# An LSTM stage whose 72 units run in a mixed order

## The diff under test

The units run in one list made by hand. All counts are now positions in this list, and the group's offset is a plain slice; the instructions per unit, tile sizes and rings stay. The numbers of a unit in the list are (windows, group, step, chain).

```diff
+def lstm_order():
+
+
+    one, two, three_, four = Windows(1, 1, 2), Windows(2, 2, 2), Windows(3, 2, 2), Windows(4, 4, 1)
+
+    def step(w, g, s):
+        return [(w, g, s, c) for c in range(w.chains)]
+
+    def in_turn(a, b):
+        return [x for pair in zip(a, b) for x in pair]
+
+    def behind(a, b):
+        return [a[0], a[1], b[0], a[2], b[1], a[3], b[2], b[3]]
+
+    singles = step(one, 1, 0)
+    last, begin, second = step(three_, 1, 2), step(four, 0, 0), step(four, 0, 1)
+    return (step(one, 0, 0) + step(two, 0, 0) + in_turn(step(two, 0, 1), singles[:4]) + step(three_, 0, 0)
+            + in_turn(step(three_, 0, 1), singles[4:]) + behind(step(three_, 0, 2), step(two, 1, 0))
+            + step(two, 1, 1) + step(three_, 1, 0) + step(three_, 1, 1)
+            + last[:2] + begin[:1] + last[2:3] + begin[1:2] + last[3:] + begin[2:3] + second[:2] + begin[3:]
+            + second[2:] + step(four, 0, 2) + step(four, 0, 3))
...
+        order = lstm_order()
+        at = {(w.p, g, s, c): n for n, (w, g, s, c) in enumerate(order)}
+        last_of = {(w.p, b): n for n, (w, g, s, c) in enumerate(order) if s == w.p - 1 for b in w.batches(g, c)}
+        packed = [n for n, o in enumerate(order) if o[0].p > 1]
...
+        def ready_to_pack(eng, n):
+            w, g, s, c = order[n]
+            v = packed.index(n)
+            if v >= XR:
+                eng.wait_ge(sums, packed[v - XR] + 2)
+            if s == 0:
+                eng.wait_ge(outd, max(last_of[w.p - 1, b] for b in w.batches(g, c)) + 1 + R)
...
+            def unit(n):
+                w, g, s, c = order[n]
+                pe.wait_ge(gated, n + 1)
                 if s:
-                    pe.wait_ge(outd, k - w.chains + (1 + R))
+                    pe.wait_ge(outd, at[w.p, g, s - 1, c] + 1 + R)
...
+            for n in range(len(order)):
+                unit(n)
...
+                squash(n)
                 if n:
-                    tanh_cell(*order[n - 1])
-                if n + 2 < len(order) and order[n + 2][0].p > 1:
-                    pack_high(*order[n + 2])
-            tanh_cell(*order[-1])
+                    tanh_cell(n - 1)
+                if n + 2 in packed:
+                    pack_high(n + 2)
...
+                update(n)
                 if n:
-                    output(*order[n - 1])
-            output(*order[-1])
```

More of the change, by code:

```diff
@@ L1333, with __init__ @@
 class Windows:
-    def __init__(self, p, nb, groups, before, recur_before):
+    def __init__(self, p, nb, groups):
         self.p, self.nb, self.groups = p, nb, groups
@@ L1341, in __init__, with batches @@
         self.chains = B // nb // groups
[L1342 to L1354, removed]
+    def batches(self, g, c):
+        first = g * (B // self.groups) + c * self.nb
+        return range(first, first + self.nb)
     def tokens(self, a, g, c, s):
         w = self.nb * S
-        v = a[:, bass.ds(g * (self.chains * w) + c * w, w)]
-        v = v.rearrange("q (b m) -> q b m", m=S)
+        o = g * (self.chains * w) + c * w
+        v = a[:, o:o + w].rearrange("q (b m) -> q b m", m=S)
         return v[:, :, s:s + self.p * (self.nw - 1) + 1:self.p]
@@ L1401, in cells @@
+        at = {(w.p, g, s, c): n for n, (w, g, s, c) in enumerate(order)}
+        last_of = {(w.p, b): n for n, (w, g, s, c) in enumerate(order) if s == w.p - 1 for b in w.batches(g, c)}
+        packed = [n for n, o in enumerate(order) if o[0].p > 1]
+        recurrent = [sum(o[2] > 0 for o in order[:n]) for n in range(len(order))]
+        singles = [sum(o[0].p == 1 for o in order[:n]) for n in range(len(order))]
+        def cells(n):
+            w, g, s, c = order[n]
             if w.p == 1:
-                return C1st[:, i % 2, 0:w.n]
+                return C1st[:, singles[n] % 2, 0:w.n]
@@ L1429, in unit @@
                 else:
-                    v = k - plan[1].before
+                    v = packed.index(n)
                     pe.wait_ge(staged, v + 1)
@@ L1433, in unit @@
                     xh, xl = w.shaped(xsH[:, v % XR, 0:w.n]), w.shaped(xsL[:, v % XR, 0:w.n])
-                hh, hl = w.shaped(sH[:, c % 4, 0:w.n]), w.shaped(sL[:, c % 4, 0:w.n])
                 for gate in (0, 1, 2, 3):
@@ L1437, in unit @@
                         continue
-                    bank = w.shaped(ps[4 * u + gate][:, 0:w.n])
+                    bank = w.shaped(ps[4 * (n % 2) + gate][:, 0:w.n])
                     o = ((w.p - 1) * NG + gate) * P
@@ L1442, in unit @@
                     if s:
+                        hh, hl = w.shaped(sH[:, c, 0:w.n]), w.shaped(sL[:, c, 0:w.n])
                         o += 4 * NG * P
@@ L1448, in _, with pack_low @@
             pe.sem_inc(sums, 1)
-            for w, g, i in order:
-                unit(w, g, i)
+            for n in range(len(order)):
+                unit(n)
         @block.gpsimd
         def _(pool):
[L1454 to L1458, removed]
+            def pack_low(n):
+                w, g, s, c = order[n]
+                ready_to_pack(pool, n)
+                pool.tensor_copy(w.shaped(xsL[:, packed.index(n) % XR, 0:w.n]), w.tokens(res.HL, g, c, s).bitcast(F32))\
                     .then_inc(staged, 1)
-            for w, g, i in order:
-                if w.p > 1:
-                    pack_low(w, g, i)
+            for n in packed:
+                pack_low(n)
         @block.scalar
@@ L1467, in _, with tanh_cell, squash @@
             act.sem_inc(gated, 2)
[L1469 to L1479, removed]
+            def tanh_cell(n):
+                w = order[n][0]
+                act.wait_ge(cell, n + 1)
+                act.wait_ge(outd, n + (R - 1))
+                act.activation(TC[:, n % 2, 0:w.n], cells(n), ACT.Tanh).then_inc(tcd, 1)
+            def squash(n):
+                w, g, s, c = order[n]
+                act.wait_ge(sums, n + 2)
+                act.wait_ge(outd, n + 1 + R - GR)
                 for gate in ((0, 2, 3) if not s else (0, 2, 1, 3)):
                     o = (w.p - 1) * NG + gate
-                    ins = act.activation(gates[:, k % GR, gate, 0:w.n], ps[4 * u + gate][:, 0:w.n],
+                    ins = act.activation(gates[:, n % GR, gate, 0:w.n], ps[4 * (n % 2) + gate][:, 0:w.n],
                                          ACT.Tanh if gate == 2 else ACT.Sigmoid,
@@ L1485, in squash, with pack_high @@
                 ins.then_inc(gated, 1)
[L1487 to L1491, removed]
+            def pack_high(n):
+                w, g, s, c = order[n]
+                ready_to_pack(act, n)
+                act.activation(w.shaped(xsH[:, packed.index(n) % XR, 0:w.n]), w.tokens(res.HH, g, c, s).bitcast(F32),
                                ACT.Copy).then_inc(high, 1)
-            for n, (w, g, i) in enumerate(order):
-                squash(w, g, i)
+            for n in range(len(order)):
+                squash(n)
                 if n:
-                    tanh_cell(*order[n - 1])
-                if n + 2 < len(order) and order[n + 2][0].p > 1:
-                    pack_high(*order[n + 2])
-            tanh_cell(*order[-1])
+                    tanh_cell(n - 1)
+                if n + 2 in packed:
+                    pack_high(n + 2)
+            tanh_cell(len(order) - 1)
         @block.vector
@@ L1504, in _, with update @@
             dve.sem_inc(outd, R)
[L1506 to L1509, removed]
+            def update(n):
+                w, g, s, c = order[n]
+                k = w.n
+                dve.wait_ge(gated, n + 3)
                 if not s:
-                    dve.tensor_tensor(cells(w, i), gates[:, k % GR, 0, 0:n], gates[:, k % GR, 2, 0:n],
+                    dve.tensor_tensor(cells(n), gates[:, n % GR, 0, 0:k], gates[:, n % GR, 2, 0:k],
@@ L1512, in update @@
                                       ALU.mult).then_inc(cell, 1)
                     return
-                r = w.recurrent(g, i)
-                dve.tensor_tensor(IG[:, u, 0:n], gates[:, k % GR, 0, 0:n], gates[:, k % GR, 2, 0:n],
+                dve.tensor_tensor(IG[:, n % 2, 0:k], gates[:, n % GR, 0, 0:k], gates[:, n % GR, 2, 0:k],
                                   ALU.mult).then_inc(igd, 1)
-                dve.tensor_tensor(C[:, c, 0:n], gates[:, k % GR, 1, 0:n], C[:, c, 0:n],
+                dve.tensor_tensor(C[:, c, 0:k], gates[:, n % GR, 1, 0:k], C[:, c, 0:k],
@@ L1518, in update @@
                                   ALU.mult).then_inc(fcd, 1)
[L1519 to L1527, removed]
+                dve.wait_ge(igd, recurrent[n] + 1)
@@ L1528, in output @@
+                dve.wait_ge(fcd, recurrent[n] + 1)
+                dve.tensor_tensor(C[:, c, 0:k], IG[:, n % 2, 0:k], C[:, c, 0:k], ALU.add).then_inc(cell, 1)
+            def output(n):
+                w, g, s, c = order[n]
+                k = w.n
+                dve.wait_ge(tcd, n + 1)
+                dve.tensor_tensor(hf[:, n % 2, 0:k], gates[:, n % GR, 3, 0:k], TC[:, n % 2, 0:k],
                                   ALU.mult).then_inc(hfd, 1)
```

(14 more changed lines are left out.)

## What the kernel has to compute

```python
for p in range(1, MAX_SKIP + 1):          # 1, 2, 3, 4
    nw = Tv // p
    wins = h[:, :nw * p, :].reshape(Bv * nw, p, Hd)
    last = _lstm_last(Wih[p - 1], Whh[p - 1], bih[p - 1], bhh[p - 1], wins)
    idx = jnp.arange(nw) * p + (p - 1)
    h = h.at[:, idx, :].set(last.reshape(Bv, nw, Hd))

def step(carry, x_t):                     # zero initial state
    g = x_t @ Wih.T + h @ Whh.T + bias
    i, f, gg, o = jnp.split(g, 4, axis=-1)
    c = sigmoid(f) * c + sigmoid(i) * tanh(gg)
    h = sigmoid(o) * tanh(c)
```

## Baseline

| | before |
|---|---|
| median of 3 runs | 1325.7 us |
| profiled execution: its time, its span | 1319.37 us, 1317.8 us |
| PE, ACT, DVE, POOL busy over the span | 77%, 63%, 70%, 38% |
| window 970 to 1000 us: PE, ACT, DVE busy of 30 us | 28.07, 23.22, 24.73 us |
| window 1000 to 1030 us: PE, ACT, DVE busy of 30 us | 25.07, 24.05, 24.52 us |
| first gate start to last, LSTM stage | 818.1 to 1086.4 us |

### Profiler output for the unedited kernel

How to read it: one execution, slowest core, us unless ns; L and a number is a source line. 1 busy time by engine, 2 the same in 40 slices (tenths; PEclk the granted TensorE clock), 3 DMA queues, 4 the chain that set the end, 5 groups by cost and what they waited for, 6 DMA issues and landing times. The chain is left out here.

```text
span 1317.8 us, 17659 instructions
## 1 busy us (share of the span) xinstructions
PE 1011.6 (77%) x4731; PEld 822.2 (62%) x4731; DVE 920.9 (70%) x2519; ACT 836.2 (63%) x1578; POOL 502.0 (38%) x596
## 2 busy tenths in 40 slices
PE   1795658734999999962478788998888995749996
PEld 1564337622878788751367676677887875638775
DVE  6565868894666667642577773977888777748886
ACT  3684757585888888752244443977778774636663
POOL 1254630003777777615777740021222112312221
PEclk9898875555999999976689898999999995559998
DMA  5498002102899889874233110000000000035561
GB/s 202 157 317 291 0 17 65 49 1 77 241 267 262 265 262 293 228 148 121 83 83 113 51 33 0 1 1 1 0 1 0 1 0 3 1 97 154 162 175 55
DMA packets 67800, 140.93 MB, mean 107 GB/s; under 512 B 14256, under 2 KB 43456, under 8 KB 59904
## 3 DMA queue, kind: packets, MB, share of 16 engines
q0 software_dynamic: 21616, 82.86, 22.8%
q1 hardware_dynamic: 46096, 57.04, 13.0%
HBM read 100.29 MB, written 39.58 MB: 106 GB/s over the span
## 5 line engine op out<-in xcount | busy, mean ns | idle before, releaser
L916 POOL DMA_INDIRECT e_xt<-token_rows,slot_token x156 | 161.3, 1034 | 177.3 <-POOLq L90 130.1
L1482 ACT ACTIVATE g_gates<-bank,lb 128x512 f32<-128x512 f32 (+1 forms) x252 | 141.6, 646 | 60.9 <-PE bank L262 57.3
L1000 DVE TENSOR_TENSOR e_hL<-e_hf,e_hH 128x512 fp32r<-128x512 f32 x156 | 108.1, 693 | 99.4 <-ACT e_hH L950 94.0
L1458 POOL CAST g_xsL<-HL 128x512 fp32r<-128x512 f32 (+1 forms) x56 | 48.8, 874 | 244.1 <-PE bank L262 176.1
L1157 POOL DMA_INDIRECT f_y<-slot_rows,pos x128 | 123.7, 966 | 39.0 <-issue 39.0
L946 ACT ACTIVATE e_hf<-bank,e_bias 128x512 f32<-128x512 f32 x156 | 108.0, 692 | 17.9 <-PE bank L262 7.8
L260 PE MATMUL bank<-g_xsH,lwL 128*128 128x512 f32 (+1 forms) x204 | 75.3, 369 | 19.9 <-ACT g_xsH L1491 18.1
L950 ACT ACTIVATE e_hH<-bank,e_bias 128x512 fp32r<-128x512 f32 x117 | 80.3, 686 | 0.0
L261 PE MATMUL bank<-g_xsL,lwH 128*128 128x512 f32 (+1 forms) x204 | 73.8, 362 | 0.0
L262 PE MATMUL bank<-g_xsH,lwH 128*128 128x512 f32 (+1 forms) x204 | 73.6, 361 | 0.0
L260 PE MATMUL bank<-e_hH,e_w 128*128 128x512 f32 x156 | 62.5, 400 | 12.4 <-DVE e_hL L1000 12.2
(11 more groups left out here) (369 smaller groups left out, 3338.2 us busy)
## 6 DMA issues: line engine op xcount, KB each, us to landing
e_w<-split_parts POOLq DMA_DIRECT2D x39, 1024.0 KB, 6.8
split_parts<-b_parts SPq DMA_DIRECT2D x16, 1024.0 KB, 5.0
last_w<-last_parts POOLq DMA_DIRECT2D x32, 512.0 KB, 4.8
slot_rows<-e_yt SPq DMA_DIRECT2D x39, 256.0 KB, 4.8
b_raw<-in_tosplit SPq DMA_DIRECT2D x16, 512.0 KB, 5.9
XT<-in_x_tm SPq DMA_DIRECT2D x4, 1024.0 KB, 8.0
token_rows<-d_xt SPq DMA_DIRECT2D x16, 256.0 KB, 2.3
last_parts<-e_parts SPq DMA_DIRECT2D x8, 512.0 KB, 6.6
```

Source lines behind the costliest of these rows:

```text
L916: pool.indirect_dma_start(out=xt[:, j % XR, k, :], out_offset=None, in_=xs, in_offset=bass.IndirectOffsetOnAxis(ap=res.slot_token[:, c:c + ...
L1000: dve.tensor_tensor(hL[:, c % R, :], hf[:, c % 2, :], hH[:, c % R, :].bitcast(F32), ALU.subtract).then_inc(lod, 1)
L1458: pool.tensor_copy(w.shaped(xsL[:, v % XR, 0:w.n]), w.tokens(res.HL, g, c, s).bitcast(F32))\
L1482: ins = act.activation(gates[:, k % GR, gate, 0:w.n], ps[4 * u + gate][:, 0:w.n], ACT.Tanh if gate == 2 else ACT.Sigmoid, bias=res.lb[:, o ...
```

## On the chip

The kernel now needs 1.8% more time.

The kernel after takes 1351.19 us (median of 4 runs, 1342.03 to 1353.69). Its ratio to the kernel before is 1.0179, 95% interval 1.0136 to 1.0222: of 1325.7 us that is 23.7 us more (18.0 to 29.4). The profiled execution has a span of 1350.9 us, before 1317.8 us. Each ratio compares with executions of the kernel before taken in the same session and leaves out those over 1.5% above the fastest of their kernel, so it can differ from the quotient of the medians.

What follows compares the result with a forecast made beforehand. No single LSTM engine was held full: TensorE set runs of long units, ScalarE runs of short ones, with banks and packs reaching two units ahead. 3.3 + 1 - 1.5 + 6.7 = 9.5 us more gave 1335 us, range 1325 to 1343.

Steps and rivals of the forecast that it cites:

- The rival to the other side: LSTM stage: ScalarE's backlog, not latency, makes most gaps; sixteen mixed units regain 0.80 us each, 1319 us; no separate chance.
- the mixed units: Short units between long ones: 0.66 us more each, five beside 512-column units +3.3 us; beside 340-column units about 1 us.
- fewer runs of short units: LSTM order: having fewer runs of units without recurrence was claimed to return about 1.5 us.
- the dependence near the end: Fourth length-4 chain: first step only two units ahead of its second; TensorE stands still 6.67 us, booked as 6.7.
- The run's price: Runs of short units before the change: ScalarE sets 2.84 us each, leaving 0.80 us of TensorE empty.
- The mixed price: Short unit between 512-column long ones: ScalarE takes 3.50 us, the short unit covers 2.04, leaving a 1.46 us gap.

## Review

### Why the prediction was wrong

A unit is one step of one chain, short without recurrence (9 matmuls) or long with it (24); the stretch is the time from the first gate start to the last in the LSTM stage.

The main cause of the loss, shown: short units put between long ones leave TensorE waiting for the pack, a copy of the next long unit's input that ScalarE makes behind the previous long unit's gates, and one pair of dependent steps stands too close at the end. With the eight mixed units of length 1 put back into one run, the LSTM stretch fell from 287.3 to 280.5 us; with the end put back in turn, to 278.5 us; with both, to 271.7 us, against 268.3 us before, and the time was within its uncertainty of the kernel before (1.0005). With the order kept and ScalarE's copy moved ahead of the gates where its data are long done, the stretch fell to 272.9 us; the old order with the same early copy was not run, so this doesn't split the loss exactly.

The direction and both mechanisms were forecast: a mixed order loses because banks and packed inputs reach only two units ahead, and a chain's first step two units ahead of its second makes TensorE stand still. The forecast was 9.5 us, to 1335 us, in a range up to 1343 us; a time over 1% above before had been given a chance of 0.32. The kernel took 1351.19 us, 23.7 us more by the ratio (18.0 to 29.4), of which the two traces show 19.0 us in the LSTM stretch. What differs outside it isn't tied to the order: the new code in the old order ran at 0.9984 of before, with a stage that started later still; over the eight traces, all with the same code outside this stage, its start scatters from 816.8 to 838.0 us, and behind the last gate start the kernels before and after take 231.4 and 230.3 us. The rival to the other side, that ScalarE's backlog makes the gaps and mixing returns them, didn't happen. Three terms of the sum were mis-sized, roughly as follows: the mixed units were put at 3.3 + 1 = 4.3 us and gave back 6.8 when eight of them were moved; fewer runs of short units were to return 1.5 us, and 3.4 us were lost instead; the dependence near the end was put at 6.7 us and gave back 8.8. Forecast 4.3 - 1.5 + 6.7 = 9.5 us, measured 6.8 + 3.4 + 8.8 = 19.0 us.

1. *A mixed short unit was said to cost 0.66 us more than one in a run.* The run's price, 2.84 us, was read from units whose input is packed. The eight units that were moved have length 1 and need no pack. In the trace of the kernel before they start 2.39 us apart for much of their run (844.59, 846.98, 849.37):

```profile
...
842.20 0.50 PE L260 MATMUL bank<-HH,lwL 128*128 128x512 f32 x1 [0.51 <-ACT g_gates L1482]
...
844.14 0.39 PE L262 MATMUL bank<-HH,lwH 128*128 128x512 f32 x1
844.59 0.50 PE L260 MATMUL bank<-HH,lwL 128*128 128x512 f32 x1
...
846.98 0.50 PE L260 MATMUL bank<-HH,lwL 128*128 128x512 f32 x1
...
849.37 0.50 PE L260 MATMUL bank<-HH,lwL 128*128 128x512 f32 x1
```

The mixed price was too low as well: gates, tanh and pack take 3.50 us, but from one unit's start to the next it is 3.84 us, with 0.20 us from the short unit's first matmul to the gates' start and 0.14 us from the pack's end to the next unit. Against 2.39 us the loss is 3.84 - 2.39 = 1.45 us beside 512-column units, and 3.23 - 2.39 = 0.84 us (mean of four) beside 340-column units, for which about 1 us in all had been booked. Two of the starts in the run lie 2.84 and 2.85 us apart, so the whole is a little less than four of each: the eight units and the last of length 1 ahead of them take 23.60 us from start to start before (831.73 to 855.33) and 31.81 us after, 8.2 us more. The stretch got back 6.8 us when the eight were moved: the long units between them take 0.6 us less as well, but the four first steps of length 3 then stand behind long units and take 2.15 us longer (12.97 instead of 10.82 us).

2. *Fewer runs of short units were said to return 1.5 us.* With the units of length 1 in one run and the end in turn, 3.4 us stay lost instead. Most of it lies in the four first steps of length 3, second group: 975.19 - 964.98 = 10.21 us from first to next long unit before, 1000.48 - 987.50 = 12.98 us after, and 12.98 us with both repairs too. They now follow directly on 512-column long units, whose gates take longer, and they read the outputs of these units. The first group's four take 0.8 us longer with both repairs (12.97 us, 12.19 before). The rows of TensorE in this place, before, then after, and the pack that ScalarE can't start:

```profile
...
968.10 0.39 PE L260 MATMUL bank<-g_xsH,lwL 128*128 128x340 f32 x1 [1.56 <-ACT g_xsH L1491]
...
970.33 0.39 PE L260 MATMUL bank<-g_xsH,lwL 128*128 128x340 f32 x1 [0.62 <-ACT g_xsH L1491]
...
```

```profile
...
991.33 0.39 PE L260 MATMUL bank<-g_xsH,lwL 128*128 128x340 f32 x1 [2.29 <-ACT g_xsH L1491]
...
995.05 0.62 PE L260 MATMUL bank<-g_xsH,lwL 128*128 128x340 f32 x1 [2.09 <-POOL g_xsL L1461]
...
```

```profile
...
994.13 0.66 ACT L1491 ACTIVATE g_xsH<-HH 128x340 fp32r<-128x340 f32 x1 [1.11 <-DVE HL L1535]
...
```

TensorE also ran at the lower clock here. Windows (length, then busy us of PE, weight load, DVE, ACT and POOL with their counts, granted clock, DMA share, GB/s), before and after:

```profile
...
965.00:975.20 10.20, 6.42 (x38) 5.44 (x37) 9.54 (x18) 9.84 (x22) 4.04 (x5) 1.00 0.01 2
...
```

```profile
...
993.20:999.90 6.70, 4.85 (x17) 4.69 (x18) 6.53 (x11) 4.93 (x11) 3.17 (x4) 0.50 0.00 1
...
```

All this is read from the rows; no run put these four back alone, and how the 2.8 us divide among the longer gates, the wait for the outputs and the clock stays open.

3. *The dependence at distance two was priced at 6.7 us.* The wait itself was right: 1067.79 - 1060.93 = 6.86 us between two matmul starts that else lie 0.23 us apart (869.16 - 867.34 = 1.82 us for eight steps). What the sum left out, and so put at nothing, is the unit behind it, whose matmuls took 7.15 us from first to last start (1067.79 to 1074.94) instead of 5.21, at a lower granted clock. Together that is 6.63 + 1.94 = 8.57 us, and the stretch gave back 8.8 us with the end in turn.

The advice in the Trainium skill (Perfetto Trace Analysis, Optimization Strategy) that performance may be improved by interleaving regimes with different most-contended engines is the idea of the change. In the form tried here the traces don't bear it out: it made the stage 7% longer (287.3 against 268.3 us), since a place in ScalarE's queue and one dependence, not an engine's busy time, set the pace. Whether mixing pays once both are mended is open: the early copy and the end in turn were not run together, and 272.9 - 8.8 = 264.1 us is an estimate for that from the two single runs; the old order might gain by the early copy too, as TensorE waited 18.1 us for it before.

### What to carry to other kernels

Before long and short units are interleaved, write down for each buffer how many units ahead it reaches and in which place of its queue the producer fills it: what the short unit doesn't cover of the long unit's drain becomes idle time, even if no engine is full. Price a run by the same kind of unit that is moved, start to start, and check every new distance between a result and its reader. Moving a producer ahead in its queue is only free where its own inputs are long done.

### What the runs showed of the hardware

The prediction had no term for the lower clock behind a single wait. Windows around the gap of the kernel after (length, then busy us of PE, weight load, DVE, ACT and POOL with their counts, granted clock, DMA share, GB/s):

```profile
...
1056.00:1061.00 5.00, 5.00 (x24) 4.08 (x22) 4.70 (x8) 2.77 (x5) 0.00 (x0) 1.00 0.01 3
1061.00:1067.70 6.70, 0.32 (x2) 0.00 (x0) 3.71 (x6) 3.95 (x6) 1.09 (x1) 0.79 0.00 1
1067.70:1071.00 3.30, 3.21 (x8) 2.56 (x9) 0.00 (x0) 0.00 (x0) 0.00 (x0) 0.50 0.00 0
1071.00:1075.00 4.00, 4.00 (x18) 3.26 (x17) 0.00 (x0) 0.00 (x0) 0.00 (x0) 0.92 0.00 0
1075.00:1080.00 5.00, 5.00 (x24) 4.14 (x23) 2.07 (x4) 3.96 (x6) 1.10 (x1) 1.00 0.00 0
...
```

In the 5 us ahead of the gap the granted clock is 1.00 (2.4 GHz). TensorE is busy 0.32 of the next 6.70 us, and when it starts again the clock is 0.50 (1.2 GHz): matmuls of 512 columns start 0.42 us apart (1068.36 to 1068.78) instead of 0.23, until the clock is back at 1.00 in the window from 1075.00. One unit cost 1.9 us more by this, with no row that waits.
